# Layer-norm roots, the scores' wait, the place of the weight splitting and the last sums changed together, with another order of a turn's steps

## Chip, cores and metric

One core of one Trainium2 chip. The metric is the device time of one launch in microseconds (us). The engines are PE (matmul; PEld is its weight load), DVE, ACT, POOL and SP (it only issues DMAs). A queue of an engine is written with a q (SPq, ACTq).

## What the kernel computes

32 images of 3 x 84 x 84 and 32 texts of 128 tokens go through one fused block. The reference, cut to its stages:

```python
h = tok(x)                      # 16x16 patches -> 25 tokens of 192, 12-head attention among them
h = concat([h, txt(x_txt)], 1)  # 128 text tokens: 6-qubit circuit of gathered parameters -> 192
h = h + attn(layernorm(h))      # sequence of 153, one scores matrix (inner width 768), softmax
h = h + ffn(layernorm(h))       # 16 experts, 4 of 8 groups, then 4 experts a token, and a shared expert
def layernorm(x): return (x - mean) / sqrt(var + 1e-5)
# ffn: y = sum over the 4 chosen experts of w * (silu(x Wu + bu) * (x Wg + bg)) Wd + w bd, plus the shared one
```

Everything is fp32 (the experts' products split each operand into a high and a low part).

## The kernel before

**Two phases.** The first goes through eight turns of four images each (`TURNS = 8`, `BB = 4`). A turn has five tiles of 128 tokens (`TILES = 5`: four of text, one with the four images' 25 tokens each). The second phase runs 104 pairs of 128-row blocks through the experts (the shared expert's blocks are 20 of the pairs: 14 first, 6 last), scatters the experts' rows to a table `ytok` in HBM, and then sums, tile by tile, 40 tiles (`add_up`).

**A turn's steps.** A turn is cut into three stages with numbered steps. `image`: 0 patch embedding (PE L1394) with its bias (DVE L1081, L1082), 1 keys, queries and values (PE L1402 to L1409; ACT copies the keys into `kdiag` and the queries into `qT`, DVE copies the values into `vbd`), 2 the image scores (PE L1422, then DVE L1099 and L1100 into `iprob`), 3 their exponential, 4 their transposes, 5 values weighted (PE L1439, DVE L1112), evT, 6, embA, embB, 7 the tokens' embeddings into `h`, 8 the first layer norm's statistics and roots (`ln_finish`, DVE L1017 to L1028), 9 its scaling. `attend`: 0 transposes of `xn`, 1 the products with the folded query-key matrix `MA`, `MB` (PE L1482, L1483, into `yzA`, `yzB`), 2 scores, 3 exponentials, 4 transposes, 5 and 5b weighted sums, 6 output and residual `h2`, 7 second layer norm, 8 its scaling into `rowbuf`. `route`: 0 and 1 transposes of `rowbuf`, 2 and 2b gate logits (PE L1547 to L1551), 3 and 4 the choice of experts on DVE, 5 positions (PE L1557 to L1564), 6 the slots (`slot_i`, DVE L1242), 7 POOL's 20 indirect DMAs that scatter the rows (L777).

**What sets the order.** `order()` has a table that gives each step a place; step `i` of turn `t` stands at `10 * t + table[i]`, all are sorted, and `run` writes this one sequence out on every engine. The table reaches to 37.35, so the steps of four turns are interleaved. Each engine works its instructions off in this order, and semaphores join the engines. A buffer or a PSUM bank is shared by steps of several turns: `bank` tiles c0 to c2 belong to the image steps, a0 to a2 to `attend`, r0 and r1 to `route`. Route step 0 on PE waits for `slot_ready` of the turn before (bank r1), and `attend` 8 of a turn waits until the rows of two turns before are scattered (`rowbuf` has two buffers).

**The experts' weights** come in 16 pieces through two staging buffers that lie in `h2`'s last two turns. SP loads the first two once the last circuit is done (`ev_ready`). For each piece ACT rounds it into `wx` (the high part, L812) and DVE subtracts (the low part, L1289 or L1291). `WEIGHT_STEPS` ties the pieces to image steps 1, 3, 6 and 8 of turns 3 to 6: ACT and DVE do a piece right after their part of that step. With piece 0 they also split the biases `bug`.

**The start.** DVE works out the circuit of turns 0 and 1, POOL those of turns 2 and 3 and of turns 4 to 7; only then does POOL take up its steps (route 5 and 7).

**The roots.** `ln_finish` runs on 128 x 5 numbers and waits on DVE's own semaphore after nearly every instruction (`own.link`). It runs twice a turn.

**The last sums.** SP loads tile k of `ytok` into one of 8 slots of `yt` once tile k - 8 is summed. DVE adds four rows of 192 in two instructions, adds `h2` (L1347), and adds the bias product from PSUM (L1350). ACT's queue stores the tile.

## Time and profile before

| what | value |
|---|---|
| median of 3 runs | 800.28 us (797.49 to 808.19) |
| the profiled execution | 796.07 us |
| its span, first to last instruction | 794.2 us |
| PE, DVE, POOL, ACT busy in the span | 79%, 70%, 59%, 40% |
| mean granted TensorE clock | 0.863 of full speed |

The profiled execution is 1.9 us longer than its span. In the chain that ended last PE has 50%, DVE 19%, POOL 10%, DMAs 6%. A row of the timeline gives the start, the duration of the group, the engine and line, the operation with output and input and, in square brackets, how long the engine had been idle before it and what ended this.

### The profile page before, as it was taken

What the parts mean: (1) busy time and instruction counts of PE and PEld (TensorE: products, weight loads), DVE (VectorE), ACT (ScalarE), POOL (GpSimd) and SP (SyncE); (2) the same over time, 40 slices, a digit from 0 to 9 for tenths busy, and PEclk for the clock granted to TensorE, in tenths of its full rate; (3) what the DMA queues carried; (4) which work ended last, traced back from release to release, by engine and by line L of the source; (5) the groups of instructions that cost most, each with busy time, mean ns of one, the idle gap of its engine ahead of it and who ended that gap; (6) DMA issues with size and microseconds to landing.
All of it is one profiled execution on the core that took longest, in us unless ns stands there. A gap on an engine that the chain in (4) does not pass through costs nothing.

```text
span 794.2 us, 18966 instructions
## 1 busy us (share of the span) xinstructions
PE 629.2 (79%) x5168; PEld 560.9 (71%) x5168; DVE 559.1 (70%) x2247; ACT 316.7 (40%) x790; POOL 466.9 (59%) x700
## 2 busy tenths in 40 slices
PE   3729879669787887977773789999999999999550
PEld 2617758549576675847573789999899999997440
DVE  1674375836759395857564668888788878888997
ACT  0204433242444443333311335666566666652000
POOL 7783999937074553717476773776676767760000
PEclk8767998877899899999875699999999999999555
DMA  5400010044233343213237674665666666658884
GB/s 172 117 7 22 1 54 2 4 140 164 88 129 121 118 146 113 106 53 116 79 119 217 234 244 111 191 191 178 183 192 191 192 178 198 194 181 246 287 278 148
DMA packets 71278, 113.28 MB, mean 143 GB/s; under 512 B 12208, under 2 KB 55128, under 8 KB 70904
## 3 DMA queue, kind: packets, MB, share of 16 engines
q1 hardware_dynamic: 48842, 67.60, 28.9%
q0 software_dynamic: 16768, 40.72, 14.6%
q10 hardware_dynamic: 5568, 3.76, 1.5%
q8 instruction: 46, 0.75, 0.4%
q14 instruction: 54, 0.44, 0.2%
HBM read 61.78 MB, written 51.65 MB: 143 GB/s over the span
## 4 chain that ended last, share of the span: by engine, by line
PE 50%; DVE 19%; POOL 10%; issue 7%; DMA 6%; SPq 5%; ACT 2%; DVEq 0%; ACTq 0%; POOLq 0%
PE bank L1372 11%; DMA xr<-xs 3%; DVE yt L1345 3%; PE bank L1482 3%; SPq L676 2%; PE bank L1613 2%; PE bank L1611 2%; PE bank L1607 2%; PE bank L1483 2%; PE bank L1608 2%; PE bank L1609 2%; PE bank L1631 2%; PE bank L1630 2%; DVE ot L1346 2%; DVE ot L1347 2%
## 5 line engine op out<-in xcount | busy, mean ns | idle before, releaser
L777 POOL DMA_INDIRECT xs<-rowbuf,slot_i x160 | 157.0, 981 | 141.5 <-DVE slot_i L1242 94.4
L801 POOL DMA_INDIRECT ytok<-ysb,yidx x168 | 161.6, 962 | 72.4 <-issue 46.3
L1304 DVE TENSOR_TENSOR hl_l<-bank,hl_h 128x256 fp32r<-128x256 f32 x208 | 77.5, 415 | 21.9 <-ACT hl_h L812 19.5
L812 ACT CAST hl_h<-bank 128x512 fp32r<-128x512 f32 x104 | 61.0, 587 | 45.8 <-PE bank L1372 39.9
L1372 PE MATMUL bank<-ident,xr 128*128 128x128 f32 x416 | 65.3, 282 | 10.2 <-DMA xr<-xs 6.5
L1607 PE MATMUL bank<-wx,hl_h 128*128 (+1 forms) x208 | 68.1, 327 | 0.0
L941 ACT ACTIVATE glu<-bank 128x256 f32<-128x256 f32 x104 | 40.1, 386 | 68.3 <-PE bank L1613 65.9
L1629 PE MATMUL bank<-wx,a_h 128*128 (+1 forms) x208 | 63.9, 307 | 0.5 <-DVE h L1324 0.5
L1310 DVE TENSOR_TENSOR act_t<-bank,glu 128x256 f32<-128x256 f32 x104 | 44.2, 425 | 26.3 <-ACT glu L941 24.9
L1611 PE MATMUL bank<-wx,hl_l 128*128 (+1 forms) x208 | 58.8, 283 | 3.5 <-DVE hl_l L1304 3.5
L1613 PE MATMUL bank<-wb,hl_l 66*128 (+1 forms) x208 | 59.7, 287 | 0.0
L1608 PE MATMUL bank<-wx,hl_h 128*128 (+1 forms) x208 | 58.9, 283 | 0.0
L1609 PE MATMUL bank<-wx,hl_h 128*128 (+1 forms) x208 | 58.8, 283 | 0.0
L1631 PE MATMUL bank<-wx,a_h 128*128 (+1 forms) x208 | 57.6, 277 | 0.0
L1630 PE MATMUL bank<-wx,a_l 128*128 (+1 forms) x208 | 57.1, 274 | 0.0
L1372 PEld LDWEIGHTS bank<-ident,xr 128*128 128x128 f32 x416 | 46.2, 144 | 12.6 <-DMA xr<-xs 8.5
L1316 DVE TENSOR_TENSOR a_l<-bank,a_h 128x256 fp32r<-128x256 f32 x104 | 43.2, 415 | 0.1
L1611 PEld LDWEIGHTS bank<-wx,hl_l 128*128 128x128 f32 x208 | 39.7, 191 | 3.8 <-DVE hl_l L1304 3.8
L1629 PEld LDWEIGHTS bank<-wx,a_h 128*128 128x128 f32 x208 | 39.8, 191 | 1.9 <-issue 1.1
L1372 PE MATMUL bank<-ident,act_t 128*128 128x128 f32 x208 | 40.6, 276 | 0.1
L1607 PEld LDWEIGHTS bank<-wx,hl_h 128*128 128x128 f32 x208 | 40.4, 194 | 0.3 <-issue 0.3
L1608 PEld LDWEIGHTS bank<-wx,hl_h 128*128 128x128 f32 x208 | 40.5, 195 | 0.0
(383 smaller groups left out, 1815.0 us busy)
## 6 DMA issues: line engine op xcount, KB each, us to landing
xr<-xs SPq DMA_DIRECT2D x168, 144.0 KB
yt<-ytok SPq DMA_DIRECT2D x32, 384.0 KB
xd<-rowbuf SPq DMA_DIRECT2D x8, 640.0 KB, 3.4
xr<-xd SPq DMA_DIRECT2D x20, 256.0 KB
patch_sb<-in_patches_dram SPq DMA_DIRECT2D x8, 384.0 KB, 3.7
out_dram<-ot ACTq DMA_DIRECT2D x32, 96.0 KB
ytok<-ysb,yidx POOLq DMA_INDIRECT x168
xs<-rowbuf,slot_i POOLq DMA_INDIRECT x160
```

Source lines behind the costliest of these rows:

```text
L777: pool.indirect_dma_start(out=xs[turn // GT], in_=rowbuf[turn % 2][:, t, :], in_offset=None, out_offset=bass.IndirectOffsetOnAxis(ap=slot_ ...
L801: pool.indirect_dma_start(out=ytok, in_=ysb[:, n % SLOTS_Y, j, :], in_offset=None, out_offset=bass.IndirectOffsetOnAxis(ap=yidx[:, n % SLO ...
L1304: v.tensor_tensor(hl_l[rows, q % 2, cols], XT[q % 2][rows, cols], hl_h[rows, q % 2, cols].bitcast(F32), ALU.subtract)\
L1372: return nc.tensor.transpose(dst, src, ident[:, :])
L1607: mm(o, high[:, A], w[j](WA_H, WA_L), start=True, stop=False)
L1608: mm(o, high[:, A], w[j](WA_L, WB), start=False, stop=False)
L1609: mm(o, high[:, B], w[j](WB, WD_H), start=False, stop=False)
L1611: mm(o, low[:, A], w[j](WA_H, WA_L), start=False, stop=False)
L1613: ins = mm(o, low[0:DB + 2, B], w2[j], start=False, stop=True)
L1629: mm(o, a_h[:, q % 2, c], w[j](WD_H, WD_L), start=True, stop=False)
L1630: mm(o, a_l[:, q % 2, c], w[j](WD_H, WD_L), start=False, stop=False)
L1631: mm(o, a_h[:, q % 2, c], w[j](WD_L, WCOLS), start=False, stop=True).then_inc(S["dn_done"], 1)
```

## The change

Four changes, and new numbers in the table of the order.

- **Roots.** The first guess comes from one instruction (a multiply-add on the bits) and not from a shift and a multiply-add; three Newton steps of three instructions become a first step of three and a last one of four. Three small instructions ahead of them read `mv` and don't wait for each other.
- **Scores' wait.** PE's image step 2 no longer waits for `v_ready` (DVE's copies into `vbd`); the wait stands in image step 4, ahead of the transposes that overwrite bank c0.
- **Weights' place.** The pieces begin three steps later: piece 0 at image step 8 of turn 3, piece 15 at step 6 of turn 7.
- **Last sums.** POOL adds `h2` to the fourth loaded row of each tile; DVE waits for this (`h2_added`) in place of the load and drops its own addition.

```diff
-RSQRT_MAGIC = float(0x5f3759df)
+RSQRT_MAGIC = float(0x5f1ffff9)
+ROOT_SCALE = 0.375
+ROOT_B = 0.703952253 * ROOT_SCALE
+ROOT_A = 2.38924456 * ROOT_B
...
-    image = {0: 0.00, 1: 1.98, 2: 2.89, 3: 4.70, 4: 5.32, 5: 5.91, "evT": 6.93, 6: 7.30, "embA": 7.55, "embB": 8.89, 7: 8.95, 8: 9.82, 9: 10.69}
+    image = {0: 0.00, 1: 1.68, 2: 2.60, 3: 4.15, 4: 4.68, 5: 5.04, "evT": 8.10, 6: 7.51, "embA": 9.13, "embB": 8.92, 7: 8.95, 8: 9.74, 9: 11.24}
...
-        WEIGHT_STEPS = {("image", k, t): 4 * (t - 3) + j for t in range(3, 7) for j, k in enumerate((1, 3, 6, 8))}
+        WEIGHT_STEPS = {("image", k, t): 4 * (t - 3) + j - 3 for t in range(3, TURNS) for j, k in enumerate((1, 3, 6, 8))
+                        if 0 <= 4 * (t - 3) + j - 3 < len(staged)}
...
+            pool.wait_ge(S["y0_ready"], NPAIR)
+            pool.wait_ge(S["y1_ready"], NPAIR)
+            for k in range(TURNS * TILES):
+                pool.wait_ge(S[f"yt_in{k % SLOTS_T}"], 16 * TILE_LOADS[k])
+                last = yt[:, k % SLOTS_T, TOPK - 1, :]
+                pool.tensor_tensor(last, last, h2[:, k, :], ALU.add).then_inc(S["h2_added"], 1)
...
-                own.link(v.tensor_scalar(vare[:, :], mv[:, :, 1], EPS, None, ALU.add))
-                own.mark(v.tensor_scalar(nhalf[:, :], vare[:, :], -0.5, None, ALU.mult))
-                root = rstd[:, :].bitcast(I32)
-                own.link(v.tensor_scalar(root, vare[:, :].bitcast(I32), 1, None, ALU.logical_shift_right))
-                own.link(v.tensor_scalar(root, root, -1.0, RSQRT_MAGIC, ALU.mult, ALU.add))
-                for _ in range(3):
-                    own.link(v.tensor_tensor(nt[:, :], rstd[:, :], rstd[:, :], ALU.mult))
-                    own.link(v.tensor_tensor(nt[:, :], nt[:, :], nhalf[:, :], ALU.mult))
-                    own.link(v.scalar_tensor_tensor(out=rstd[:, :], in0=nt[:, :], scalar=1.5, in1=rstd[:, :], op0=ALU.add, op1=ALU.mult))
+                own.mark(v.tensor_scalar(vare[:, :], mv[:, :, 1], EPS, None, ALU.add))
+                own.mark(v.tensor_scalar(nhalf[:, :], mv[:, :, 1], EPS, -ROOT_B, ALU.add, ALU.mult))
+                own.link(v.tensor_scalar(vscale[:, :], mv[:, :, 1], EPS, ROOT_SCALE ** -2, ALU.add, ALU.mult))
+                own.link(v.tensor_scalar(rstd[:, :].bitcast(I32), vare[:, :].bitcast(I32), -0.5, RSQRT_MAGIC, ALU.mult, ALU.add))
+                own.link(v.tensor_tensor(nt[:, :], rstd[:, :], rstd[:, :], ALU.mult))
+                own.link(v.tensor_tensor(nt[:, :], nt[:, :], nhalf[:, :], ALU.mult))
+                own.link(v.scalar_tensor_tensor(out=rstd[:, :], in0=nt[:, :], scalar=ROOT_A, in1=rstd[:, :], op0=ALU.add, op1=ALU.mult))
+                own.link(v.tensor_tensor(nt[:, :], rstd[:, :], rstd[:, :], ALU.mult))
+                own.link(v.tensor_tensor(nt[:, :], nt[:, :], vscale[:, :], ALU.mult))
+                own.link(v.scalar_tensor_tensor(out=nt[:, :], in0=nt[:, :], scalar=-10.0 / 3.0, in1=nt[:, :], op0=ALU.add, op1=ALU.mult))
+                own.link(v.scalar_tensor_tensor(out=rstd[:, :], in0=nt[:, :], scalar=5.0, in1=rstd[:, :], op0=ALU.add, op1=ALU.mult))
...
-                dve.wait_ge(S[f"yt_in{k % SLOTS_T}"], 16 * TILE_LOADS[k])
+                dve.wait_ge(S["h2_added"], k + 1)
...
-                own.link(v.tensor_tensor(o, o, h2[:, k, :], ALU.add))
...
                 if s == 2:
                     pe.wait_ge(S["qT_ready"], turn + 1)
-                    pe.wait_ge(S["v_ready"], 4 * turn + 4)
...
                 if s == 4:
+                    pe.wait_ge(S["v_ready"], 4 * turn + 4)
```

The order table changes in all three stages (one line of it is shown). In a full turn the sequence of steps differs in these places: image 9 of the turn before now stands ahead of `attend` 6, route 5 ahead of image 2, image 3 ahead of route 0 and `attend` 2, image 6 ahead of route 3 and evT, and route 4 ahead of image 7.

DVE in a full turn (turn 5), around the slots and `attend` 2 (`nmax`, `nbias`): the weight piece of image step 3 is `wx<-h,wx`. Before:

```order
L1242 TENSOR_SCALAR slot_i<-top 128x20 [waits dve_own]
L1139 TENSOR_REDUCE nmax<-bank 128x3 [waits ascore_done]
L1142 TENSOR_REDUCE nmax<-bank 128x2 [waits ascore_done]
L1144 TENSOR_SCALAR nbias<-nmax 128x5 [waits dve_own]
L1289 TENSOR_TENSOR wx<-h,wx 64x7x128 [waits stage_high]
L1004 COPY x2A<-bank 128x128 [waits x2_done]
L1004 COPY x2B<-bank 65x128
```

Now:

```order
L1257 TENSOR_SCALAR slot_i<-top 128x20 [waits dve_own]
L1304 TENSOR_TENSOR wx<-h,wx 64x7x128 [waits stage_high]
L1154 TENSOR_REDUCE nmax<-bank 128x3 [waits ascore_done]
L1157 TENSOR_REDUCE nmax<-bank 128x2 [waits ascore_done]
L1159 TENSOR_SCALAR nbias<-nmax 128x5 [waits dve_own]
L1017 COPY x2A<-bank 128x128 [waits x2_done]
L1017 COPY x2B<-bank 65x128
```

The piece moved from behind `nbias` to ahead of `nmax`.

DVE in the same turn, from the copy of the transposed probabilities (`xpB`) into route 3, which begins with `lsum` and chooses groups. Before:

```order
L1004 COPY xpB<-bank 128x4x128 [waits pT_done]
L1196 TENSOR_REDUCE lsum<-lg 128x5 [waits lexp_ready]
L1197 RECIPROCAL lsum<-lsum 128x5 [waits dve_own]
L1198 TENSOR_TENSOR score<-lg,lsum 128x80 [waits dve_own]
L1199 TENSOR_TENSOR sbias<-score,bias_sb 128x5x16 [waits dve_own]
L1201 TENSOR_TENSOR gsum<-sbias 128x5x8 [waits dve_own]
```

Now:

```order
L1017 COPY xpB<-bank 128x4x128 [waits pT_done]
L1304 TENSOR_TENSOR wx<-h,wx 64x7x128 [waits stage_high]
L1211 TENSOR_REDUCE lsum<-lg 128x5 [waits lexp_ready]
L1212 RECIPROCAL lsum<-lsum 128x5 [waits dve_own]
L1213 TENSOR_TENSOR score<-lg,lsum 128x80 [waits dve_own]
L1214 TENSOR_TENSOR sbias<-score,bias_sb 128x5x16 [waits dve_own]
L1216 TENSOR_TENSOR gsum<-sbias 128x5x8 [waits dve_own]
```

Before, the piece of image step 6 stood behind the whole of route 3; it moved ahead of it. On ACT the rounding that this piece waits for (`stage_high`) stands right behind the copies `ioA` and `ioB` in both kernels; these three moved ahead of evT's copy.

PE in the same turn, from the last transposes of `xn` (`attend` 0) to the scores of the images (`kdiag`, `qT`) and the positions (`keep_b`). Before:

```order
L1372 MATMUL bank<-ident,xn 65x128
L1422 MATMUL bank<-kdiag,qT 32x128 [waits kdiag_ready,v_ready,qT_ready]
L1422 MATMUL bank<-kdiag,qT 32x128 x11
L1557 MATMUL bank<-keep_b,tri_b 128x80 [waits keep_ready]
L1560 MATMUL bank<-keep_b,ones_b 128x64
L1560 MATMUL bank<-keep_b,ones_b 128x48
L1560 MATMUL bank<-keep_b,ones_b 128x32
L1560 MATMUL bank<-keep_b,ones_b 128x16
L1564 MATMUL bank<-ksum,ones_b 128x80 [waits ksum_ready]
```

Now:

```order
L1386 MATMUL bank<-ident,xn 65x128
L1571 MATMUL bank<-keep_b,tri_b 128x80 [waits keep_ready]
L1574 MATMUL bank<-keep_b,ones_b 128x64
L1574 MATMUL bank<-keep_b,ones_b 128x48
L1574 MATMUL bank<-keep_b,ones_b 128x32
L1574 MATMUL bank<-keep_b,ones_b 128x16
L1578 MATMUL bank<-ksum,ones_b 128x80 [waits ksum_ready]
L1435 MATMUL bank<-kdiag,qT 32x128 [waits kdiag_ready,qT_ready]
L1435 MATMUL bank<-kdiag,qT 32x128 x11
```

The positions (route 5) moved ahead of the scores, and the scores' wait lost `v_ready`. Behind both stand the products with `MA` and `MB`.

## Rows read from the trace of the kernel before

**Rows 1.** Windows: length; busy PE, PEld, DVE, ACT, POOL; PEclk; DMA; GB/s.

```profile
249.50:294.20 44.70, 36.31 (x343) 30.08 (x344) 30.70 (x154) 18.34 (x50) 21.81 (x26) 0.92 0.39 131
725.00:794.20 69.20, 32.46 (x116) 24.12 (x114) 61.26 (x160) 5.56 (x10) 0.00 (x0) 0.54 0.76 242
```

**Rows 2.** Waits over the whole span: us in total, times, longest.

```profile
PE bank L1422 <- issue: 24.2, 8, 4.9
ACT wx L812 <- DMA h<-in_wuA_in_dram: 9.8, 1, 9.8
```

**Rows 3.** Timeline of a full turn (turn 5), PE, ACT and DVE.

```profile
250.21 1.31 PE L1372 MATMUL bank<-ident,xn 128*128 128x128 f32 x10
251.82 0.58 ACT L812 COPY xpB<-bank 65x512 f32<-65x512 f32 x1
253.16 0.17 DVE L1028 SCALAR_TENSOR_TENSOR nmr<-mv,rstd 128x5 f32<-128x5 f32 x1
253.24 1.51 DVE L1004 COPY vbd<-bank 32x192 f32<-32x192 f32 x4
254.84 0.86 PE L1422 MATMUL bank<-kdiag,qT 128*32 128x128 f32 x24 [3.32 <-issue]
257.05 0.56 DVE L1100 TENSOR_TENSOR iprob<-bank,imax 128x384 f32<-128x384 f32 x1
262.12 0.29 DVE L1004 COPY yzA<-bank 128x128 f32<-128x128 f32 x1 [4.09 <-PE bank L1483]
263.78 0.17 DVE L1242 TENSOR_SCALAR slot_i<-top 128x20 int32<-128x20 f32 x1
268.75 1.09 DVE L1289 TENSOR_TENSOR wx<-h,wx 64x896 fp32r<-64x896 f32 x1
270.42 0.45 PE L1547 MATMUL bank<-gbias,ones 128*128 128x80 f32 x2 [1.78 <-DVE x2B L1004]
275.97 0.69 DVE L1004 COPY xpB<-bank 128x512 f32<-128x512 f32 x1 [1.70 <-PE bank L1372]
277.62 0.93 ACT L812 CAST wx<-h 128x896 fp32r<-128x896 f32 x1
```

**Rows 4.** Windows in that turn, columns as in rows 1.

```profile
256.30:259.80 3.50, 3.50 (x6) 1.19 (x5) 1.67 (x5) 1.04 (x2) 0.00 (x0) 0.51 0.88 290
273.30:276.80 3.50, 3.50 (x20) 3.15 (x20) 1.74 (x8) 1.29 (x4) 2.67 (x3) 0.52 0.34 126
```

**Rows 5.** Timeline of turn 2 (first row) and turn 3 (the others).

```profile
119.51 0.29 DVE L1004 COPY yzA<-bank 128x128 f32<-128x128 f32 x1 [4.78 <-PE bank L1483]
155.98 1.50 DVE L1004 COPY vbd<-bank 32x192 f32<-32x192 f32 x4
157.59 1.51 PE L1422 MATMUL bank<-kdiag,qT 128*32 128x128 f32 x24 [4.90 <-issue]
160.87 0.94 ACT L812 CAST wx<-h 128x896 fp32r<-128x896 f32 x1 [9.75 <-DMA h<-in_wuA_in_dram]
169.81 0.29 DVE L1004 COPY yzA<-bank 128x128 f32<-128x128 f32 x1 [4.30 <-PE bank L1483]
```

**Rows 6.** Timeline of POOL, right behind the 20 scatters that began at 264.24.

```profile
289.77 1.35 POOL L724 TENSOR_TENSOR kpad<-kpad 128x80 f32<-128x80 f32 x3
```

**Rows 7.** Groups of instructions: DVE's in the last sums; POOL's of 192.

```profile
L1347 DVE TENSOR_TENSOR ot<-ot,h 128x192 f32<-128x192 f32 x40 | 14.3, 358 | 1.4
L381 POOL TENSOR_TENSOR LS<-TS 128x192 f32<-128x192 f32 x10 | 5.7, 587 | 0.4
```

**Rows 8.** DVE L1207 (ns, least/median/most); its longest, and POOL at that time.

```profile
L1207 DVE TENSOR_TENSOR sbias<-sbias,drop x8: 241/243/1624, 134.9 to 434.8; 128x80 f32<-128x80 f32 x8
134.85 1.62 DVE L1207 TENSOR_TENSOR sbias<-sbias,drop 128x80 f32<-128x80 f32 x1
134.48 1.89 POOL L381 TENSOR_TENSOR TS<-KT,LS 128x768 f32<-128x768 f32 x1
```

**Rows 9.** Window within the last sums, columns as in rows 1.

```profile
748.00:768.00 20.00, 11.97 (x38) 8.86 (x38) 18.76 (x50) 1.73 (x3) 0.00 (x0) 0.50 0.87 285
```

More of the change, by code:

```diff
@@ L88, in order @@
 def order():
-    image = {0: 0.00, 1: 1.98, 2: 2.89, 3: 4.70, 4: 5.32, 5: 5.91, "evT": 6.93, 6: 7.30, "embA": 7.55, "embB": 8.89, 7: 8.95, 8: 9.82, 9: 10.69}
-    attend = {0: 12.76, 1: 13.25, 2: 14.43, 3: 16.30, 4: 16.56, 5: 17.35, "5b": 19.80, 6: 20.09, 7: 20.82, 8: 22.89}
-    route = {0: 23.94, 1: 25.07, 2: 25.72, "2b": 26.38, 3: 26.63, 4: 28.95, 5: 33.15, 6: 34.22, 7: 37.35}
+    image = {0: 0.00, 1: 1.68, 2: 2.60, 3: 4.15, 4: 4.68, 5: 5.04, "evT": 8.10, 6: 7.51, "embA": 9.13, "embB": 8.92, 7: 8.95, 8: 9.74, 9: 11.24}
+    attend = {0: 11.99, 1: 13.11, 2: 14.49, 3: 15.93, 4: 17.46, 5: 18.48, "5b": 19.63, 6: 21.25, 7: 21.44, 8: 22.26}
+    route = {0: 24.47, 1: 24.67, 2: 24.83, "2b": 27.20, 3: 27.75, 4: 28.72, 5: 32.59, 6: 33.53, 7: 40.55}
     steps = [(10 * t + at, stage, i, t) for t in range(TURNS)
@@ L225, in early_fusion @@
         ln = [{n: sb1(f"{n}{i}", [P, TILES, w] if w else [P, TILES])
-               for n, w in (("stats", 6), ("mv", 2), ("vare", 0), ("nhalf", 0), ("rstd", 0), ("nt", 0), ("nmr", 0))} for i in range(2)]
+               for n, w in (("stats", 6), ("mv", 2), ("vare", 0), ("nhalf", 0), ("vscale", 0), ("rstd", 0), ("nt", 0), ("nmr", 0))} for i in range(2)]
         xn = sb1("xn", [P, TILES, D + 1])
@@ L311, in early_fusion @@
             xr_in0 xr_in1 xr_in2 xr_in3 xr_in4 xr_in5 xr_in6 xr_in7 xt_done high_ready low_ready lowB_ready ug_done sl_ready act_ready at_done ah_ready al_ready dn_done y0_ready y1_ready
-            yidx_ready y_out0 y_out1 y_out2 y_out3 yt_clear yt_in0 yt_in1 yt_in2 yt_in3 yt_in4 yt_in5 yt_in6 yt_in7 sum_ready
+            yidx_ready y_out0 y_out1 y_out2 y_out3 yt_clear yt_in0 yt_in1 yt_in2 yt_in3 yt_in4 yt_in5 yt_in6 yt_in7 h2_added sum_ready
             out_stored0 out_stored1 out_stored2 out_stored3 out_stored4 out_stored5 out_stored6 out_stored7""".split()
@@ L1014, in ln_finish @@
                 carry_wait()
-                mv, vare, nhalf, rstd, nt = (stat[k] for k in ("mv", "vare", "nhalf", "rstd", "nt"))
+                mv, vare, nhalf, vscale, rstd, nt = (stat[k] for k in ("mv", "vare", "nhalf", "vscale", "rstd", "nt"))
                 for t in range(TILES):
```

## The prediction, made before the changed kernel was run

> **What bounds the kernel now.** I read the windows first, then the waits, then the timeline of one full turn, and last the groups of the end. The windows show two kinds of stage where something can be won. A full turn takes 44.7 us, in which PE is busy 36.3, DVE 30.7, POOL 21.8 and ACT 18.3 us [rows 1]: nobody is full, so a turn is a chain that goes from engine to engine, and what shortens it is a wait on that chain. In the last 69.2 us DVE alone is nearly full (61.3) and POOL is idle [rows 1]. Between the two lies the experts' phase, which no edit touches.
>
> The waits name the two edited places. PE sat idle 24.2 us in 8 times ahead of L1422, the scores of the images, and ACT once 9.8 us ahead of its first weight piece, on a DMA [rows 2].
>
> The timeline of turn 5 shows what this wait is. PE's transposes of `xn` end at 251.52; L1422 starts at 254.84, 3.32 us later. In between DVE ends the second layer norm (`nmr`, 253.16) and copies `vbd` until 254.75 [rows 3]: the scores wait for the values, which they don't read. Then the products run behind them until 262.1, where DVE, idle 4.09 us, takes them up (`yzA`), and with `slot_i` (263.78) the next stretch begins [rows 3]. Part of that lateness is the clock: from 256.3 to 259.8 the granted clock is 0.51, the level of 1.2 GHz, behind the idle stretch of 3.32 us, and PE is busy all the time [rows 4]. A second such stretch, 273.3 to 276.8 at 0.52, follows two shorter stalls [rows 4].
>
> **Scores' wait and clock, a full turn.** With the wait gone, PE can go on at 251.5. The keys and queries are long there, and `xT_act`, which the products need, comes at 252.40 [rows 3]. The scores (0.86) and the positions (0.3) fill the time, so the products start near 252.8. They took 6.2 us, of which 3.5 at half clock; at full clock this is 1.75 less, so they end near 257.3. DVE takes them up when its own queue is through: `iprob` ends at 257.61 [rows 3], less 0.8 for two shorter roots, but its scores come a little closer then; I take 257.2 in place of 262.12. So **4.9 us** per full turn at `slot_i`: 3.3 of the stall, 1.6 of the clock. If the clock stays down all the same it is 3.3; if the second slow stretch goes too (3.5 us at half), it is 6.6. I take 4.9, since the idle time ahead of the slow stretch is what goes.
>
> **The order.** (a) The piece of image 3 stood between `nbias` and the copies `x2A`, `x2B`, and PE waited 1.78 us for `x2B` ahead of L1547. Its 1.09 us [rows 3] now lie in DVE's idle time ahead of `nmax`: **-1.1**. (b) The piece of image 6 now stands directly behind DVE's `xpB`, ahead of route 3. DVE is free there at 276.66; ACT's rounding, which it needs, ran from 277.62 to 278.55, behind evT's copy [rows 3]. With evT's copy (0.5) behind it, it ends near 278.0: DVE waits **+1.4**, and DVE's work from there to the next turn's first products has no gap. (c) The other moved steps (positions ahead of scores, image 9 ahead of `attend` 6, route 4 ahead of image 7) leave each engine's sum alone, and what they delay is not waited for in the timeline: 0, at worst +0.5 a turn.
>
> **Roots.** A link of this chain costs 0.17 us [rows 3] and some 0.03 of waiting. Ahead of `nmr` there were 12 such links, now 10 and two that overlap: 0.5 less a call. One of the two calls of a turn lies on the path, the other ends in `vbd`, which nobody waits for now: **-0.5** a turn. Were both on the path it would be -1.0.
>
> So a full turn with weight pieces before and after gives -4.9 - 1.1 + 1.4 - 0.5 = -5.1.
>
> **Weights' place, turn 3.** Here the scores ran at 157.59, after 4.90 us of idle, ACT stood for the DMA until 160.87, and DVE took the products up at 169.81 [rows 5]. The DMA itself waits for the last circuit on POOL, which doesn't move. Now neither stall is there: the products depend on DVE's `vbd` (155.98 to 157.48) and the copies behind it (0.5), hence on 158.0, less 0.5 for the roots, and 0.9 for the last narrow products: 158.5. That is -11.3. The pieces of image 3 and 6 are gone from this turn: -2.2. In sum **-13.5**. Piece 0 at image 8 comes some 20 us after its data.
>
> **Sum of the turns.** Turns 0 and 1: -1. Turn 2: DVE's idle time ahead of `yzA` was 4.78 [rows 5], all of which goes: -4.8. Turn 3: -13.5. Turns 4, 5, 6: 3 x -5.1 = -15.3. Turn 7 now carries three pieces that it didn't: -4.9 - 0.5 + 2.5 = -2.9. The last layer norms: -0.5. Together **-38**.
>
> What is late next? POOL: its 20 scatters of turn 2 began at 264.24 and its next work at 289.77 [rows 6], 25.5 us, and `attend` 8 two turns on needs them landed; with landing I take 27 us after `slot_i`. In a turn of 39.6 us that step comes 33 us after it: enough. The last two turns have no image steps and are much shorter, so there POOL is at its limit, and I count nothing more for them. At the start POOL can't scatter turn 0 before its circuits are done at about 157; the rows have landed at about 187, and turn 4 asks for them at about 189.
>
> **Last sums.** DVE made 50 instructions in 20 us, four a tile: 1.6 us a tile, and the one that goes costs 0.36 [rows 7, 9]. If POOL's addition were free, 1.24 us were left. Two bounds. Above: in that window the DMA engines were busy 0.87 of the time at 285 GB/s [rows 9]; full, that is 328, and a tile moves 20 x 285 / 12.5 = 456 KB, so 1.39 us. The best is 40 x 0.25 = -10. Below: POOL takes 0.587 us for 192 elements [rows 7], and DVE and POOL don't run side by side here: L1207 takes 0.24 us, but 1.62 us where POOL's 1.89 us instruction was under way, and it ended 0.1 us after it [rows 8]. Two of DVE's three remaining instructions are like L1207 (two inputs from SBUF); the last reads PSUM. If POOL gets in between those two, a tile costs 1.24 + 0.59 = 1.83, or +9 in all; if it always falls beside the third, 1.24 + 0.3, or -3. POOL starts when its tile lands, at no fixed point, so I take the middle: **0**, with -10 and +9 kept.
>
> The Trainium skill says it as a rule ("SBUF — State Buffer", section "Who interferes with whom"): a DVE instruction with two SBUF inputs contends with a GpSimd instruction that reads SBUF, and the later of the two blocks fully. By this the last sums gain nothing or little; this trace agrees, with the 1.62 us above. Without the rule the diff alone would promise 40 x 0.36 = 14.
>
> **The forecast.** 796.07 - 38 + 0 = 758. The median of the runs lies 4.2 above the profiled execution; I add half: **760 us**. A measurement of this kernel tells about 2% from no change: under 784.3 is faster, over 816.3 slower.
>
> **Rivals.**
> 1. *The clock and DVE keep what the wait gives.* PE stays at the lower level in each turn, and DVE's `iprob` and the new wait at image 6 fill the gap. For it: from `xpB` on, DVE's queue has no gap into the next turn. Against it: its 4.09 us idle ahead of `yzA`. Each turn gives only some 3: -1 -3 -9.5 -9 -1 = -23.5, so 774.
> 2. *More goes than the wait.* The second slow stretch vanishes as well (-1.7 in six turns) and POOL's addition is mostly hidden (-7): 760 - 17 = 743. For it: two of the three stalls ahead of that stretch shrink. Against: POOL's conflict, and the new wait.
> 3. *POOL's scatters become the loop: slower.* DVE is denser now, and a turn's 20 scatters are POOL's whole work with 2.4 us more. They take 1.28 each now. From 2.1 us each a turn would be as long as before (20 x 2.1 + 2.4 = 44.4); at 2.5 it is 52.4 and five turns cost +39, which eats turn 3's gain too: about 819. Against: in today's turns their pace is steady.
> 4. *The new places don't hold.* If route 4's or image 6's new place stalls DVE by 3 us more a turn, the turns give -20: 778. I count it with the first.
>
> **Chances.** The forecast's case 0.5 (750 to 768), the first rival and the fourth 0.24, the second 0.21, the third 0.03, others 0.02. The range 742 to 781 leaves out the third and the ends of the first two. Faster by over 2% are the forecast, rival 2, and rival 1 almost whole: 0.92; within 2%: 0.05; slower: 0.03.
>
> **What would show it.** Right: no idle time of 3 us ahead of the scores and no slow clock behind it; full turns of 39 to 40.5 us; ACT's first piece with no wait on a DMA; turn 3 taking up `yzA` near 153, as the gains of turns 0 to 2 shift it; a wait of DVE on ACT of 1 to 1.5 us ahead of the piece of image 6; in the last sums DVE's first two instructions longer than 0.55 and 0.36 where POOL is at work, and about 1.6 us a tile. Wrong: turns over 42 us, POOL waited for in `attend` 8, or a tile under 1.45 us.

## The result, and the profile of the changed kernel

The changed kernel takes 768.36 us in the median of 4 runs (765.20 to 776.59), against 798.88 us (796.80 to 808.19) of the kernel before measured beside it: a ratio of 0.961, 95% interval 0.950 to 0.972. The profiled execution has a span of 767.5 us against 794.2 us. 760 us were predicted, with 742 to 781 as the range. It is faster, as predicted, by 31 us in the medians where 40 were forecast. 768.36 is at the very end of what the prediction called its own case (750 to 768), and nearer to the first rival's 774 than to 760.

Where `slot_i` stands in the span (timeline of DVE, us) tells where the time went. One line stands for one cycle of the loop:

```
cycle           turn 3   turn 4   turn 5   turn 6   turn 7   none     none     none    end of span
before          171.47   219.80   263.78   308.57   352.64   390.07   420.97   439.81  794.2
changed         155.23   196.59   236.89   277.36   322.07   363.17   394.83   413.66  767.5
difference      -16.2    -23.2    -26.9    -31.2    -30.6    -26.9    -26.1    -26.1   -26.7
this cycle      -16.2     -7.0     -3.7     -4.3     +0.6     +3.7     +0.8      0.0    -0.6
forecast        -19.3     -5.1     -5.1     -5.1     -2.9     -0.5 for the rest          0
```

Up to turn 6 the sum of the forecast held (-31.2 measured, -34.6 forecast). Then two cycles gave back 4.3 us where they should have won 3.4.

The forecast counted by turns, and the weight pieces of a turn stand on both sides of its `slot_i`. By this cut its -2.2 for two pieces of turn 3 belongs to the next cycle (they began at 176.32 and 190.20), so it reads about -17.1, then -7.3. Of the three pieces that turn 7 now carries, one lies in the cycle of turn 7 (316.76) and two in the next (322.16 and 337.41): about -4.4, then +1.0.

Two cycles of the kernel before, for comparison, and PE's start behind `slot_i` in it:

```profile
171.47:219.80 48.33, 40.38 (x339) 33.92 (x339) 31.08 (x153) 18.73 (x49) 21.48 (x26) 0.82 0.35 117
219.80:263.78 43.98, 36.40 (x339) 30.17 (x339) 30.35 (x153) 18.30 (x49) 22.43 (x26) 0.92 0.38 128
...
264.10 1.06 PE L1372 MATMUL bank<-ident,rowbuf 128*128 128x128 f32 x8 [2.02 <-DVE slot_i L1242]
```

The waits of the changed kernel over the whole span (us in total, times, longest):

```profile
POOL yt L820 <- DMA yt<-ytok: 35.8, 35, 3.6
PE bank L1386 <- DVE slot_i L1257: 22.4, 7, 6.7
DVE wx L1306 <- ACT wx L825: 1.6, 2, 1.0
DVE wx L1304 <- ACT wx L825: 1.6, 2, 1.0
```

Both rows of [rows 2] are gone: no wait stands ahead of the scores (L1435 now), and none of ACT ahead of its first weight piece. What now stands ahead of PE is `slot_i`.

The timeline of turn 5, which answers [rows 3] (start, us, engine line; idle before in brackets):

```profile
227.99 1.31 PE L1386 MATMUL bank<-ident,xn 128*128 128x128 f32 x10
229.40 0.86 PE L1435 MATMUL bank<-kdiag,qT 128*32 128x128 f32 x24
230.56 0.17 DVE L1043 SCALAR_TENSOR_TENSOR nmr<-mv,rstd 128x5 f32<-128x5 f32 x1
230.64 1.51 DVE L1017 COPY vbd<-bank 32x192 f32<-32x192 f32 x4
234.76 0.56 DVE L1115 TENSOR_TENSOR iprob<-bank,imax 128x384 f32<-128x384 f32 x1
235.24 0.28 DVE L1017 COPY yzA<-bank 128x128 f32<-128x128 f32 x1
236.89 0.17 DVE L1257 TENSOR_SCALAR slot_i<-top 128x20 int32<-128x20 f32 x1
237.21 1.06 PE L1386 MATMUL bank<-ident,rowbuf 128*128 128x128 f32 x8 [2.38 <-DVE slot_i L1257]
```

The scores start before `vbd`, with no idle time ahead of them. `yzA` follows `iprob` at once: the 4.09 us in which DVE stood idle there are gone. But PE has ended its products at 234.8 and stands idle again, for 2.38 us, until `slot_i`. The idle time has moved by one step.

Windows of the cycles of turns 6 and 7, and the last sums, with the columns of [rows 1]:

```profile
236.89:277.36 40.47, 35.29 (x339) 29.85 (x339) 30.38 (x150) 18.30 (x49) 22.07 (x26) 0.96 0.39 135
277.36:322.07 44.71, 41.42 (x339) 35.21 (x339) 30.28 (x150) 18.89 (x49) 21.95 (x26) 0.81 0.36 119
701.70:763.30 61.60, 30.14 (x104) 22.48 (x102) 53.27 (x119) 4.60 (x8) 24.68 (x37) 0.53 0.82 263
```

The first two have the same 339 matmuls, four weight pieces each and nearly the same DVE, ACT and POOL time. PE's busy time differs by 6.1 us and the granted clock is 0.96 and 0.81. The second, cut further:

```profile
277.40:279.40 2.00, 1.72 (x14) 1.75 (x15) 1.22 (x2) 0.62 (x2) 1.59 (x1) 0.93 0.07 24
279.50:295.50 16.00, 16.00 (x102) 14.23 (x101) 5.07 (x18) 5.37 (x20) 12.04 (x14) 0.50 0.42 147
296.00:322.00 26.00, 23.09 (x225) 18.63 (x224) 23.49 (x128) 12.80 (x28) 7.72 (x13) 1.00 0.31 106
```

For 16 us PE is busy without a break at 0.50, the level of 1.2 GHz; it starts 2 us after `slot_i`. In [rows 4] such stretches lasted 3.5 us.

Turn 3, which answers [rows 5], and the two places of the order, in the cycles of turns 6 and 7:

```profile
149.32 1.51 DVE L1017 COPY vbd<-bank 32x192 f32<-32x192 f32 x4
153.48 0.28 DVE L1017 COPY yzA<-bank 128x128 f32<-128x128 f32 x1
...
243.93 0.45 PE L1561 MATMUL bank<-gbias,ones 128*128 128x80 f32 x2 [0.53 <-DVE x2B L1017]
...
294.12 0.56 DVE L1304 TENSOR_TENSOR wx<-h,wx 64x384 fp32r<-64x384 f32 x1 [0.60 <-ACT wx L825]
```

`yzA` of turn 3 is taken up at 153.48 (before: 169.81). The piece of image 6 waits 0.60 us for ACT (up to 1.03 in other turns). PE's wait for `x2B` is 0.53 us where it was 1.78 in turn 5; in the four turns that had a piece there it was 0.99 to 1.78, 1.5 in the mean.

The last sums: one of DVE's groups before, DVE's and POOL's groups now (busy, mean ns; idle before), and one tile from the timeline now:

```profile
L1346 DVE TENSOR_TENSOR ot<-yt 128x192 f32<-128x192 f32 x40 | 14.3, 358 | 1.4
...
L1360 DVE TENSOR_TENSOR yt<-yt 128x384 f32<-128x384 f32 x40 | 24.0, 600 | 6.3 <-POOL yt L820 4.1 <-DMA out_dram<-ot 1.7
L1361 DVE TENSOR_TENSOR ot<-yt 128x192 f32<-128x192 f32 x40 | 19.0, 476 | 1.4
L820 POOL TENSOR_TENSOR yt<-yt,h 128x192 f32<-128x192 f32 x40 | 26.9, 674 | 45.1 <-DMA yt<-ytok 35.8 <-DVE h L1339 9.2
...
730.06 0.55 DVE L1360 TENSOR_TENSOR yt<-yt 128x384 f32<-128x384 f32 x1
730.15 0.90 POOL L820 TENSOR_TENSOR yt<-yt,h 128x192 f32<-128x192 f32 x1 [0.61 <-DMA yt<-ytok]
730.64 0.63 DVE L1361 TENSOR_TENSOR ot<-yt 128x192 f32<-128x192 f32 x1
```

L1361 has the shape of L1346 before, which took 358 ns; it now takes 476 in the mean: 0.36 us in 25 of the 40 tiles, and 0.62 to 0.79 in the 15 others, which all lie beside an instruction of POOL. POOL's own 192 elements take 674 ns in the mean, not 587. In the tile shown POOL starts 0.09 us behind L1360 and takes 0.90 us; L1361 then starts while POOL runs and takes 0.63: each time the later one is the longer.

### The profile page after: what moved, and what is told of

The parts are those of the page before. It is cut to its first block and busy times, and to the rows that moved or that the text cites. A ratio compares the mean times of both kernels' runs of the same rounds, so it can differ in the third digit from the quotient of the medians.

```text
span 767.5 us, 18943 instructions
## 1 busy us (share of the span) xinstructions
PE 632.3 (82%) x5168; PEld 568.1 (74%) x5168; DVE 544.0 (71%) x2175; ACT 316.0 (41%) x790; POOL 494.3 (64%) x740
## 5 line engine op out<-in xcount | busy, mean ns | idle before, releaser
L825 ACT CAST hl_h<-bank 128x512 fp32r<-128x512 f32 x104 | 61.0, 587 | 46.2 <-PE bank L1386 39.9
L820 POOL TENSOR_TENSOR yt<-yt,h 128x192 f32<-128x192 f32 x40 | 26.9, 674 | 45.1 <-DMA yt<-ytok 35.8
L1643 PEld LDWEIGHTS bank<-wx,a_h 128*128 128x128 f32 x208 | 39.4, 190 | 2.2 <-issue 0.8
L1622 PEld LDWEIGHTS bank<-wx,hl_h 128*128 128x128 f32 x208 | 40.5, 195 | 0.0
```

The costliest lines, as they stand in the source:

```text
L1622: mm(o, high[:, A], w[j](WA_L, WB), start=False, stop=False)
L1643: mm(o, a_h[:, q % 2, c], w[j](WD_H, WD_L), start=True, stop=False)
```

## The experiments

"Before" is the kernel before, "changed" the changed one. Each ratio is to runs of the kernel before on the same chip, with its 95% interval. The profiled execution of each kernel is one execution; its time between two `slot_i` depends on where the low clock falls in it, so kernels are compared by the ratio first. The kernel before itself has medians from 798.9 to 808.7 us on the chips used, so times of two kernels from different chips are not subtracted. The expectations name kernels by labels: `e6_early` is the one that frees bank r1 early, `e10_gaps` the one with the weight pieces in DVE's idle places, `e11` the one with ten extra transposes.

### One part at a time, on the kernel before

**The scores' wait alone.**

```diff
-                    pe.wait_ge(S["v_ready"], 4 * turn + 4)
...
                 if s == 4:
+                    pe.wait_ge(S["v_ready"], 4 * turn + 4)
```

> The kernel before with the scores' wait alone moved to image step 4. Forecast's terms: turns 0 and 1 -1, turn 2 -4.8, turn 3 little (ACT's DMA wait still holds the products back), turns 4 to 7 4 x -4.9: about -25, ratio 0.97; no wait of PE of 3 us ahead of L1422 and no slow clock behind it. Rival 1 (the clock or DVE keeps it): -15 or less, with the slow stretches elsewhere in a turn.

Measured: 793.62 us, ratio 0.986 (0.979 to 0.994): by the ratio -11, not -25, and inside rival 1's -15 or less. Two cycles of it, and the rows of turn 3 and of the idle time ahead of route 0:

```profile
215.36:261.42 46.06, 41.83 (x339) 36.05 (x339) 30.30 (x154) 18.19 (x49) 21.65 (x26) 0.79 0.35 122
261.42:304.25 42.83, 36.83 (x339) 31.31 (x339) 31.17 (x153) 18.57 (x49) 22.34 (x26) 0.91 0.40 132
...
161.31 0.94 ACT L812 CAST wx<-h 128x896 fp32r<-128x896 f32 x1 [15.61 <-DMA h<-in_wuA_in_dram]
...
261.74 1.44 PE L1372 MATMUL bank<-ident,rowbuf 128*128 128x128 f32 x8 [2.87 <-DVE slot_i L1242]
```

With the clock at 0.91 a cycle takes 42.8 us, with 0.79 it takes 46.1. In turn 3 nothing is won: ACT now waits 15.6 us for the DMA where it waited 9.8. And PE's idle time ahead of route 0 is 2.87 us; in the kernel before it was 2.02.

**The weights' place alone** (the change's new `WEIGHT_STEPS` line, shown in the diff above).

> The kernel before with the weights' pieces alone begun three steps later. Forecast's terms: turn 3 loses ACT's DMA wait and two pieces, some -8, turn 7 gains three pieces, +2.5: about -5, ratio 0.993. Rival: the pieces in turn 7 cost more than their 1.09 us each, because the stretch behind slot_i is at the lower clock: 0 or a loss.

Measured: runs at 786.1, 805.4, 809.4 and 811.4 us, against a median of 802.3 for the kernel before: one below it, three above it, too far apart for a ratio. The profiled execution is one of the three long ones (807.6 us span). It has a cycle of 43.9 us at 0.92 and one of 49.8 us at 0.79; in the kernel before they took 44.0 and 44.8, both at 0.92:

```profile
260.87:310.71 49.84, 42.03 (x339) 35.48 (x339) 31.22 (x153) 18.71 (x49) 21.98 (x26) 0.79 0.32 108
```

ACT's wait for the DMA is gone. What the place is worth can't be read from these four runs; from the stretch of turn 3 it can (below).

**The roots alone** (the change's `ln_finish` and constants).

> The kernel before with the new inverse roots alone. With the old wait of the scores both calls of a turn lie on the path: 2 x -0.5 x 8 = -8, at best; the forecast's term for the whole change is -0.5 a turn, -4. Rival: nothing, if the links are hidden (ratio 1.000). Ratio expected 0.992.

Measured: 813.58 us, ratio 1.010 (1.001 to 1.020): slower by 1%, where -1% was expected. The edit does what it says: from the first aggregate to `nmr` a call takes 2.60 us, not 3.14. But:

```profile
264.92:312.95 48.03, 41.93 (x339) 35.55 (x339) 30.23 (x149) 18.76 (x49) 21.26 (x26) 0.79 0.35 119
312.95:360.32 47.37, 40.96 (x339) 35.09 (x339) 29.14 (x149) 18.08 (x48) 21.92 (x26) 0.82 0.22 82
...
265.24 1.06 PE L1377 MATMUL bank<-ident,rowbuf 128*128 128x128 f32 x8 [2.02 <-DVE slot_i L1247]
```

PE's busy time in a cycle is some 5 us longer, at 0.79 to 0.82, than in the kernel before at 0.92 (36.4 us). Its idle time ahead of route 0 is 2.02 us, just as before, and yet from 266.5 to 283.5 the clock is at 0.50. So the length of this one gap doesn't decide. Its four runs have mean clocks of 0.834 to 0.843, the kernel before 0.843 to 0.861 beside it. Of the 18.5 us by which the span of the profiled execution is longer, 13.1 are there at the last `slot_i`; the rest is in the experts' phase, which the edit doesn't touch. Why 1 us less on DVE brings the low level here is open.

**POOL in the last sums alone.**

> The kernel before with POOL's addition in the last sums alone. Forecast: 0, since what DVE drops (0.36 a tile) is given back by DVE's two-input instructions that stand still beside POOL's. If POOL's addition were free: -10 (DMAs bound it), ratio 0.987; if POOL's always gets between: +9, ratio 1.011.

Measured: 802.46 us, ratio 0.997 (0.992 to 1.001): no difference that can be told, as forecast. The sums by themselves (first to last addition of the bias) are shorter by 2.4 us, 61.7 against 64.1:

```profile
L1352 DVE TENSOR_TENSOR yt<-yt 128x384 f32<-128x384 f32 x40 | 24.9, 621 | 7.0 <-POOL yt L814 5.7 <-DMA out_dram<-ot 1.0
L1353 DVE TENSOR_TENSOR ot<-yt 128x192 f32<-128x192 f32 x40 | 17.8, 445 | 1.4
```

DVE dropped 40 x 0.36 = 14.3 us, with 1.4 of idle time ahead of it [rows 7]. The two instructions that read SBUF twice took back 40 x (0.070 + 0.087) = 6.3, and new idle time 7.0; 2.4 is left. The same shows in all profiles: 64.3 to 64.4 us from the first of these additions to the end of the last in the kernels where DVE adds `h2`, 60.4 to 62.8 where POOL does.

### Two stalls side by side

The wait and the weights alone moved the first `slot_i` by +1.5 and -1.9 us, and all changes together by -16.2. So the two were made together on the kernel before.

> The kernel before with two of the changes, the scores' wait and the weights' place, and its own roots, sums and order. Alone the wait gave slot_i of turn 0 +1.5 us and the weights -1.9 us, all changes together -16.2. Theory D (turn 3 had two stalls side by side, PE's for v_ready and ACT's for the DMA, and either hides the other): the pair brings the first slot_i to 156 to 160 us, 12 to 15 us earlier than before, and the kernel to about 780, ratio 0.972. Theory E (the order or the roots make that gain): slot_i stays within 3 us of 171, the kernel near 792.

Measured: 791.83 us, ratio 0.977 (0.968 to 0.986); the first `slot_i` at 161.30. The stretch of turn 3 from the first `vbd` to `slot_i` (timeline of DVE) shows it free of what came before:

```
kernel                     vbd starts   slot_i    between
before                     155.98       171.47    15.5
wait alone                 152.53       172.94    20.4
weights alone              160.79       169.62     8.8
wait and weights           155.29       161.30     6.0
old order (below)          148.00       153.77     5.8
changed                    149.32       155.23     5.9
```

Theory D holds for the stall, though 161.30 lies a little behind the 156 to 160 that it named and the time above its 780: the weights' place takes away the DMA's stall (6.7 us), and only beside it is the wait worth something there (2.8 more). Alone, the wait brings ACT earlier to a DMA that doesn't come earlier. Theory E falls for this stretch; the rest of the way from 161.3 to 155.2 lies ahead of it. It isn't the order, since the kernel with the old order and the new roots is at 153.77. Whether it is the roots isn't shown: profiles whose code is the same up to there differ by 2 to 4 us (171.47 in the kernel before, 175.07 with the last sums alone changed; 155.23 in the changed kernel, 153.37 with its last sums on PE).

### What the order is worth

> The changed kernel with the table of the order of before, so the four other changes alone. By the forecast's terms the order is worth +0.3 a turn, so this is the same as the changed kernel, 766 to 770, ratio 0.96. By what the changes gave one at a time (the wait -1.4%, the roots +1%, the weights unclear), the order is what lets the others count: 780 to 795.

Measured: 776.23 us, ratio 0.975 (0.964 to 0.985), between the two expectations. On the wrong side for the forecast's terms: by them the old order should have been 0.3 us a turn faster. Its interval and that of the changed kernel (0.950 to 0.972) overlap a little, so the 1% is likely and not certain. Its cycles:

```profile
194.50:234.23 39.73, 35.73 (x339) 30.77 (x339) 28.90 (x149) 17.92 (x49) 22.12 (x26) 0.93 0.40 143
234.23:280.03 45.80, 41.72 (x339) 36.07 (x339) 30.18 (x149) 18.51 (x49) 21.23 (x26) 0.78 0.34 119
```

At the same clock a cycle is not longer than the changed kernel's (39.7 against 40.3 to 40.5). What is longer is the time at the low level.

These kernels can be laid side by side when a cycle is cut at DVE's copy of the transposed probabilities (`xpB`, 128x512). Ahead of it DVE waits for PE; behind it DVE has next to no gap until `slot_i`, except the 4.09 us of [rows 3]. Cycles of turns 5 to 7, us:

```
kernel              slot_i to xpB           xpB to slot_i
before              11.1, 12.2, 12.2        32.9, 32.6, 31.9
wait alone          17.3, 14.0, 17.3        28.7, 28.8, 27.2
weights alone       12.7, 16.4, 12.4        31.2, 33.5, 32.7
roots alone         14.9, 16.9, 16.1        32.7, 31.2, 31.3
wait and weights    13.0, 13.9, 18.1        28.8, 28.9, 28.7
old order           12.7, 18.1, 16.7        27.0, 27.7, 27.9
changed             11.9, 11.4, 15.5        28.4, 29.0, 29.2
```

The right column is DVE's queue: the wait takes 4 us out of it (3.8 to 4.7), the roots about 1 (two calls of 0.54 are 1.1), and the order adds 1.3. The left column is where the clock strikes: it is 3 to 6 us longer where a stretch of 10 to 20 us at the low level falls into it.

### Is it the clock or turn 7's weight pieces?

**Filling the idle time.**

```diff
                 if s == 1:
...
+                    for _ in range(20):
+                        tr(c2[:, 0:P], ident[:, :])
```

> The changed kernel, and behind the narrow products of attend 1 PE makes 20 more transposes of the identity into bank c2 (some 2.4 us in all, their result is not used), in the idle time of 2.7 to 2.9 us in which it waits for slot_i. Theory A (turn 7 and the cycle behind it lost their gain because PE's idle time ahead of route 0 is followed by 17 us at the lower level of the clock): no stretch of 10 us at 0.5 behind slot_i any more, turn 7 from 44.7 to about 40.5 us, the next cycle from 41.1 to about 38: -7 against the changed kernel, about 761, ratio to the kernel before 0.951. Theory B (the weight pieces that turn 7 now carries lengthen DVE's queue, the clock is a bystander): no gain, or up to +2 from PE's work, 768 to 770.

Measured: 765.97 us, ratio 0.963 (0.950 to 0.976), the same as the changed kernel's 0.961. The cycles of turns 6 and 7:

```profile
240.60:280.33 39.73, 37.42 (x360) 31.80 (x359) 30.44 (x149) 18.52 (x49) 22.56 (x26) 0.96 0.40 137
280.33:321.07 40.74, 38.91 (x359) 33.19 (x359) 30.19 (x149) 18.90 (x49) 22.40 (x26) 0.92 0.39 131
```

The cycle of turn 7 takes 40.7 us with the same four pieces in it, and the next, which holds turn 7's other two, 39.6. From the first to the seventh `slot_i` it takes 230.5 us, 9.1 less than the changed kernel; but it reached the first one 4.5 us later, which leaves 4.8 in the span, and nothing in the ratio. So Theory A is right on the stretch of 17 us in this profile, and its gain in the kernel's time isn't shown. Low stretches of 7 us remain in most cycles.

A second witness has no filling at all. The kernel with the last sums on PE (below) has the same code as the changed one up to those sums, and its profiled execution had the long stretch elsewhere:

```profile
153.37:199.97 46.60, 42.66 (x339) 36.36 (x339) 29.34 (x148) 18.20 (x49) 26.09 (x40) 0.79 0.41 140
199.97:240.65 40.68, 36.92 (x339) 31.31 (x339) 29.51 (x149) 18.62 (x49) 22.35 (x26) 0.92 0.39 139
281.32:321.19 39.87, 35.50 (x339) 29.86 (x339) 30.14 (x149) 18.46 (x49) 22.32 (x26) 0.94 0.40 134
```

Here the cycle of turn 7 takes 39.9 us and that of turn 4 takes 46.6 (41.4 in the changed kernel's profile). Theory B falls for the cycle of turn 7. The changed kernel's own profile says the same: its cycles of turns 6 and 7 hold four pieces each, with 3.8 and 4.0 us of DVE, and take 40.5 and 44.7 us.

The cycle behind turn 7 is another matter: 41.1 us at a clock of 0.79 in the changed kernel, 40.7 at 0.85 here, 37.4 at 0.91 in the kernel before, which has no piece in it. The next kernel takes 36.6 us for it with both pieces, at 0.91. What these two pieces, 1.7 us of DVE, cost by themselves isn't shown.

**Freeing bank r1 early.** PE's route 0 writes r1, which DVE reads only in the first instruction of the slots.

```diff
+                    v.memset(freed[:, :], 0.0).then_inc(S["r1_free"], 1)
                     own.link(v.tensor_tensor(slotv[:, :, :], slotv[:, :, :], kpad[2 * (turn % 2)][:, :, 8:], ALU.mult))
...
-                    at(pe, "slot_ready", turn)
+                    at(pe, "r1_free", turn)
```

> The changed kernel, but PE's transposes of rowbuf (route 0) wait only until DVE has read bank r1 (its first instruction of the slots), signalled by a memset of one column, and not for slot_i, 1.1 us later. Theory A: PE's idle time falls from 2.8 to 1.7 us in each turn, a turn is shorter by up to 1.1 less the memset's 0.1, and the slow stretches behind it get rarer: -5 to -10. Theory C (DVE bounds the turn from here on, not PE): 0.

Measured: 752.36 us, ratio 0.945 (0.932 to 0.958), by the ratios 1.6% or 13 us less than the changed kernel. The two intervals overlap a little (0.950 to 0.958); but beside the kernel with 20 transposes, which has the changed kernel's ratio and ran on the same chip, all four runs are shorter (749.6 to 759.8 against 762.9 to 773.2). All five cycles from turn 4 on are short (39.0, 39.5, 39.1, 39.6, 36.6):

```profile
194.71:234.24 39.53, 36.53 (x344) 31.17 (x343) 29.30 (x151) 18.60 (x49) 22.56 (x26) 0.93 0.43 144
273.31:312.89 39.58, 36.88 (x344) 31.04 (x343) 30.36 (x150) 18.79 (x49) 22.02 (x26) 0.93 0.43 135
...
233.48 1.06 PE L1388 MATMUL bank<-ident,rowbuf 128*128 128x128 f32 x8 [1.40 <-DVE freed L1251]
```

From the first to the seventh `slot_i` the mean clock is 0.92 (0.86 in the changed kernel). About 1 us a cycle is the wait itself (39.1 to 39.6 us against 40.3 and 40.5 at clocks of 0.92 to 0.96), the rest goes with the clock. All four runs have mean clocks of 0.879 to 0.888, those of the changed kernel 0.864 to 0.874. Theory C falls.

Over all profiles of this study the length of this wait goes together with the long stretches, though it doesn't decide each case. In nine kernels PE waits 2.0 us or more ahead of each route 0 step up to the sixth `slot_i`; eight of their profiles have a stretch of 16 to 21 us at the low level between the first and the sixth `slot_i`, the kernel before has one of 10. In the five kernels with at most 1.8 us of it, none is longer than 10 us.

### The last sums on PE

```diff
-                    ins = mm(bank[...], wt[:, n % 2, t * P:(t + 1) * P], bdn[0:ES, :], start=True, stop=True)
+                    ins = mm(bank[...], wt[:, n % 2, t * P:(t + 1) * P], bdn[0:ES, :], start=True, stop=False)
+                    ins = mm(bank[...], ident[:, :], h2[:, k, :], start=False, stop=True)
```

> The changed kernel, but in the last sums h2 is added by PE (a product with the identity into the bank of the bias), so neither POOL nor DVE adds it. If the lock between DVE and POOL is what keeps the last sums at 1.6 us a tile: DVE's instructions return to 0.55 and 0.36, and the sums end 5 to 9 us earlier, about 761. If the DMAs bound them: DVE stands idle instead and the time stays within 2 us of the changed kernel's 768.

Measured: 773.89 us, ratio 0.973 (0.962 to 0.984). DVE's instructions are back at 552 and 358 ns, and still the sums take 66.6 us, 5 more:

```profile
697.00:763.60 66.60, 65.27 (x184) 36.21 (x184) 46.65 (x117) 4.60 (x8) 0.00 (x0) 0.62 0.74 238
```

PE is busy 65.3 of 66.6 us. DVE waits for its product 11.5 us, and 8.1 us for the stores. I had not counted PE: the 40 products with the identity cost 34 us of it at a mean clock of 0.62 (0.50 from 730 us on). A third bound stood behind the two that I named.

### Towards a better version

**The weight pieces in DVE's idle places**, on top of the early r1:

```diff
-        WEIGHT_STEPS = {("image", k, t): 4 * (t - 3) + j - 3 for t in range(3, TURNS) for j, k in enumerate((1, 3, 6, 8))
-                        if 0 <= 4 * (t - 3) + j - 3 < len(staged)}
+        WEIGHT_STEPS = {(stage_, k, t - back): 4 * (t - 4) + j for t in range(4, TURNS)
+                        for j, (stage_, k, back) in enumerate((("image", 3, 0), ("route", 0, 2), ("route", 1, 2), ("image", 4, 0)))}
```

> The kernel of e6_early, and the 16 weight pieces stand in turns 4 to 7 at image 3, route 0, route 1 and image 4, where DVE was idle (2.7 us ahead of nmax, 4.2 us ahead of irec), not at image 1, 6 and 8, where DVE has no gap between xpB and slot_i. Theory C (DVE's queue from xpB to slot_i sets a turn): three pieces of 1.1 us and the wait for ACT's rounding of 0.6 us leave it, 2 to 3.9 us a turn in four turns, until PE's 35 us a turn bound it: -8 to -14 against e6's 752, about 742. Rival: two staging buffers don't refill within 4 us, the pieces wait for their DMA and hold nmax or the exponentials back: 752 or more.

Measured: 760.30 us, ratio 0.940 (0.933 to 0.947). DVE's queue from `xpB` on is 2 us shorter (26.3 to 27.1 us), so the theory is right on what the pieces cost. The gain of 8 to 14 us didn't come: by the ratio it is 0.5%, inside the noise. The rival is right as well: the staging buffers don't refill in time,

```profile
315.31 0.99 ACT L826 CAST wx<-h 128x960 fp32r<-128x960 f32 x1 [2.81 <-DMA h<-in_wd_dram]
317.27 0.51 ACT L826 CAST wx<-h 128x384 fp32r<-128x384 f32 x1 [0.59 <-DMA h<-in_wd_dram]
```

and the first part of a cycle is 1 us longer. Four cycles take 37.5, 39.4, 38.2 and 37.5 us, but the next one 42.6 (36.6 without this edit), at a clock of 0.80.

**Ten extra transposes on top of the early r1.**

> The kernel of e6_early, and PE makes 10 more transposes of the identity (1.2 us, result unused) behind the narrow products of attend 1, in the idle time of 1.4 to 1.8 us that is left. Theory A: the clock's low stretches of 3.5 us that are left behind slot_i go as well, -1 us a turn, 747. If the rest of the low stretches comes from PE's other stalls: 752 to 754.

Measured: 758.07 us, ratio 0.937 (0.930 to 0.944), on a chip where the kernel before takes 808.7. By the ratio it is 0.9% below the early r1 alone, which the intervals don't tell from nothing. One cycle (278.60 to 315.66) runs at a clock of 1.00 throughout and takes 37.1 us; the others have stretches of 3.5 to 7 us at the low level.

**All three**, the transposes in turns 2 to 7.

> The kernel of e10_gaps (bank r1 freed early, weight pieces in DVE's idle places) with the ten extra transposes of e11 in attend 1 of turns 2 to 7. If the two effects add (DVE's queue shorter in four turns, fewer low stretches of the clock behind the slots): turns of 36 to 38 us and some 745 us, ratio 0.925 to 0.935. If PE's other stalls and the clock behind them set the turns now: the same as e10 and e11, ratio 0.94.

Measured: 759.59 us, ratio 0.948 (0.944 to 0.952): no better than the early r1 alone. PE now has next to no idle time ahead of route 0, and the low level comes all the same, later in the cycle: from 195.5 us on, 5.6 us after `slot_i`, PE is busy for 10 us at 0.50.

```profile
195.50:205.50 10.00, 10.00 (x66) 9.43 (x67) 5.28 (x30) 5.08 (x18) 7.64 (x8) 0.50 0.66 219
```

So four kernels lie at 0.937 to 0.948, below the changed kernel's 0.961; the intervals of the pieces' and the ten transposes' kernels end below the changed kernel's (0.950), those of the other two reach into it. The early release of r1 is what they share; which of them is best is not settled. The experts' phase, which has the same code in all, takes 289.4, 293.9, 291.4 and 292.0 us in their profiles, a spread as large as what is sought.

## Why the prediction was right, and where it was not

**The place and the kind of the gain: right.** Most signs named ahead were there: no idle time ahead of the scores and no low clock right behind them, no DMA wait of ACT, `yzA` of turn 3 at 153.48 (near 153), two full cycles of 40.3 and 40.5 us, about 1.5 us a tile in the last sums, and a new wait of DVE at the piece of image 6, shorter than named (0.6 to 1.0 us, 1 to 1.5 forecast). One sign of being wrong was there as well: a turn over 42 us, the cycle of turn 7 with 44.7.

**Turn 3 and the turns ahead of it: right in sum.** -16.2 measured, -17.1 forecast by the cut at `slot_i`. That the two stalls of turn 3 fall only together was in the working, and the pair shows it: 15.5 us became 6.0.

**Scores' wait and clock, -4.9 a full turn: the step that failed.** It read "1.6 of the clock", "since the idle time ahead of the slow stretch is what goes". The idle time didn't go. DVE's queue is the path from `xpB` to `slot_i`; PE, which was 3.3 us late, is now early, and waits for `slot_i` instead: 2.4 to 3.0 us in the full turns, where it had been 2.0. Behind that wait the low level came again, for 3.5 us in some cycles and for 17 in one. Alone the edit took 4 us out of DVE's part of a cycle and gave 2 to 6 back in the other: 11 us in the kernel instead of 25. This is the first half of rival 1, and it should have had more of the chances.

**Roots, -0.5 a turn: the term of the sum that was too small.** I counted one of two calls, since "the other ends in `vbd`, which nobody waits for now". Nobody waits for `vbd`, but DVE's queue itself is the path, so both calls count: 2 x 0.54 = 1.1. (The working also has 0.8 us for shorter roots within the 4.9, so a part is counted twice. And the new chain has 9 links and two instructions that overlap, not 10 and two.)

**The sum of turns 4 to 6: luck.** -7.0, -3.7, -4.3 is -15.0, and 3 x -5.1 = -15.3 was forecast. But the -7.0 isn't a full turn's gain: that cycle has two pieces less (1.6 us of DVE), and it stood at a clock of 0.82 before and 0.91 now, with 3.1 us less of PE's busy time. What a full turn gave at nearly the same clock is 3.7 and 4.3, not 5.1.

**The order: its two terms right, its sum not.** The terms, -1.1 and +1.4, are seen as -1.25 at L1561 in the turn that was read (-0.9 in the mean of four) and +1.3 in DVE's part. That the old order measured 1% slower, where it should have been a little faster, comes with its clock (0.83 against 0.86 over those cycles), and no term had that.

**Turn 7 and behind, -2.9 and -0.5: wrong, +0.6 and +3.7.** In the cycle of turn 7 not by the pieces (39.9 us with the same code in another profile), but by 16 us at the low level in this execution. In the next cycle by the clock again (0.79 against 0.91 before, with 3.8 us more of PE's busy time for the same 203 matmuls); what its two pieces add isn't shown. The long stretch struck turn 4 in another profile, so it is to be counted as a mean cost of the kernel, not as one of turn 7.

**Last sums, 0: near.** -2.4 us in the sums alone and -2.5 in the changed kernel, inside -10 to +9 (the -10 should read -8: 1.60 less 1.39 is 0.21 a tile). POOL's instruction did get between those of DVE: 358 ns became 476, and POOL's own 587 became 674. The Trainium skill ("SBUF — State Buffer", section "Who interferes with whom") has the later of two such instructions block; this trace agrees for both engines: POOL's 0.90 us where it started behind L1360, L1361's 0.63 us where it started behind POOL. That the end of the span moved only 0.6 us is for the most part the experts' phase, which no edit touches: it took 286.7 us in the kernel before, 288.1 in the changed one, and up to 294.8 in the kernels of this study. What sets that spread was not looked into.

**The rivals.** The third (POOL's scatters) and the fourth (the new places) didn't come. The second's slow stretch stayed, even in the kernel with the early r1: 3.5 us at 0.52 to 0.53 begin 7 to 9 us behind four of its `slot_i` (204.0, 241.5, 282.5 and 320.0). The first came by half, as said above; the measured 768.36 lies between it and the forecast.

## What to carry to other kernels

Before counting a removed wait, find the queue that has no gap behind it: if it isn't the waiting engine's, that engine will wait again one step later, and there a resource that is free long before its semaphore says so (here a PSUM bank, 1.1 us) can be worth as much as the removed wait (1.6% here, against 1.4% for the scores' wait alone). Two stalls that lie side by side must be removed together; measured alone, each can look worthless or harmful. And where identical code runs at two clock levels, compare cycles at the same granted clock, or a gain of one microsecond a turn will be read as a loss of four.

## What the runs showed of the hardware

- PE stayed at the level of 1.2 GHz for 16 us while it was busy all the time (16.00 of 16.00 us at 0.50), and for 10 us in the last kernel. Such a stretch costs a cycle 4 to 6 us: 40.5 us at 0.96 against 44.7 at 0.81 in the changed kernel, 39.7 at 0.93 against 45.8 at 0.78 with the old order.
- Stretches of 16 to 21 us began within an idle time of PE ahead of route 0 or up to 2 us behind it; these idle times were 2.02 us (roots alone), 2.23 (old order) and 2.87 (changed). Stretches of 3 to 3.5 us began likewise at 2.38 us (changed) and 2.87 (scores' wait alone). In the last kernel 10 us came with no idle time of PE over 1.2 us from `slot_i` on. None of these lengths tells a short stretch from a long one; over the kernels, short waits (at most 1.8 us) had no stretch over 10 us.
- A shorter DVE chain (0.54 us twice a turn) made the kernel 1% slower (ratio 1.001 to 1.020), most of it with more time at the low level (0.80 from the first to the seventh `slot_i`, 0.88 in the kernel before).
- Two profiled executions of kernels with the same code up to the last sums had the long stretch in different cycles (turn 4 and turn 7).
